# Packing the row maxima of four query tiles into one transpose in an attention and mixture-of-experts kernel

## The chip, the cores and the metric

The kernel runs on one core of one Trainium2 chip. The metric is the device time of one execution in microseconds. Five engines work at once and each takes its instructions in order: TensorE (PE in the profile, with its weight loads as PEld), VectorE (DVE), ScalarE (ACT), GpSimd (POOL) and SyncE (SP), which issues most of the DMAs. They wait for one another by semaphores.

## What is computed

One transformer layer on 32 sequences of 256 tokens with 128 features: `x + attention(layernorm(x)) + ffn(layernorm(x))`. Attention has 16 heads of 8 dimensions and is causal. The feed-forward part sends each token to 2 of 8 experts and adds a shared one.

```python
scores = jnp.einsum('bhqd,bhkd->bhqk', q, k) / math.sqrt(hd)
scores = jnp.where(causal, scores, -jnp.inf)
attn = jax.nn.softmax(scores, axis=-1)
out = jnp.einsum('bhqk,bhkd->bhqd', attn, v)
...
probs = jax.nn.softmax(xf @ w_router, axis=-1)
top_vals, top_idx = jax.lax.top_k(probs, TOP_K)
gates = top_vals / jnp.sum(top_vals, axis=-1, keepdims=True)
...
y = jnp.einsum('eth,ehd->etd', jax.nn.silu(h1) * h3, w2)
out = jnp.einsum('etd,te->td', y, cw)
out = out + jax.nn.silu(xf @ sw1) * (xf @ sw3) @ sw2
```

The softmax needs the maximum of each row of scores. That maximum, and its way into the second product of queries and keys, is what the change is about.

## The kernel before

The 32 sequences are taken as 16 groups of two, so that a group has T = 512 tokens in NT = 4 tiles of P = 128. Each engine runs one outer loop over rounds `n` from 0 to 17, and in it an inner loop over 16 beats `b`. Round `n` does the first half of attention for group `n`, the second half for group `a = n - 1` and the closing work for group `f = n - 2`. It also runs ten blocks of expert tokens, two at a time, and the routing of group `n + 4` (up to round 11, where `n + 4` is the last group). The order of the work is written out by hand: each engine's loop says at which beat it does what.

**Scores twice.** The scores are computed once with queries on the partitions (`by_query`, L1200, into the PSUM tensor `Sc`), only for their row maxima, and once with keys on the partitions (`by_key`, L1207, into `A`), for the exponential `exp_pair` (L625). VectorE takes the maxima in `row_maxima` (L930 and L931) and writes them to `mx`. PE starts the scores of a beat only when the maxima of the beat before are done, because `Sc` has one buffer.

**The way of the maxima.** The 16 heads fall into halves `c` of 8 heads. When a half's maxima are there, `split_max` (L941, L943) negates them and writes a high and a low part to `mcol`. There each of the 4 token tiles has 128 columns of its own, of which 32 are in reach of the split: column `4h + 0` of head `h` has the high part, column `4h + 1` the low part, and the rest are zero. `transpose_max` (L1222) turns the four 128x128 tiles with four transposes into the PSUM bank `M`. `copy_max` (L631) copies 32 rows of 512 columns from `M` to `mrow` on ScalarE. `rows_of_max` (L328) sends 8 rows of high parts and 8 rows of low parts by two DMAs into rows of `qst`, the stacked queries of `by_key`, so that the product itself subtracts the maximum.

**Where it stands.** Half 0 of group `n` goes at beats 8 (split) and 9 (transpose and copy) of round `n`; half 1 of group `a` at beats 0 and 1 of the next round. Their rows are needed at beat 0 and beat 8 of the second scores, some eight beats later. `M` is one bank that many steps use in a fixed order: `shared_up` at beat 2 waits for `copy_max` of beat 1, `project_qk` at beat 10 for that of beat 9.

**The work around beat 1, on ScalarE in this order:** `exp_pair` (L625), `copy_max` (L631), then for beat 2 `copy_o` (L677), `tokens_hi` (L644) and `exp_pair`. On VectorE `tokens_lo` (L960) waits for `tokens_hi`. Then follow the routing's `count_chosen`, the maxima of beat 2, `hidden_shared` (L972, L975) and `hidden_blocks` (L964, L967). L964 needs ScalarE's `tanh_blocks` (L650). On PE, `block_hidden` (L1329) of beat 3 waits for L967.

**The work around beat 9:** PE runs `transpose_max`, then `block_hidden` (L1329), which waits for VectorE's L967, then `block_tokens` (L1305) and the scores of beat 10.

At beat 0 PE also loads ten register values (`experts_of`) that say which expert's weights each block of the round takes.

Of the kernel before, what the change touches and what calls it, by code (L numbers as in the profile page):

```python
# [10 lines left out]
ACT = mybir.ActivationFunctionType  # L11
AX = mybir.AxisListType
# [3 lines left out]
P = 128  # L16
BANK = 512
NJ = 4
ROWS = P // NJ
# [5 lines left out]
def program(nc, x, wq, bq, wk, bk, wv, bv, wo, bo, w_router, w1, w3, w2, sw1, sw3, sw2, out):  # L25
# [5 lines left out]
    NC = NG // 2  # L31
    SEQS = 2
    T = SEQS * S
    NT = T // P
    QT = S // P
# [7 lines left out]
    PARTS = 4  # L43
# [29 lines left out]
    with ExitStack() as ctx:  # L73
        def sb(name, shape, dt=F32):
            return ctx.enter_context(nc.sbuf_tensor(name, shape, dt))
# [11 lines left out]
        ident, ident_r = sb("ident", [P, P]), sb("ident_r", [P, P], F32R)  # L87
# [27 lines left out]
        qst = [sb(f"qst{i}", [P, NG, T], F32R) for i in range(2)]  # L115
        kst = [sb(f"kst{i}", [P, NG, T], F32R) for i in range(2)]
        va = [sb(f"va{i}", [P, NT, H // 2, 3, HALF]) for i in range(2)]
        mx = sb("mx", [P, NC, NT, NJ, 2])
        mcol = sb("mcol", [P, NC, NT, P])
        mrow = sb("mrow", [ROWS, T])  # L120
        pt = sb("pt", [P, SLOTS, 2, 3 * P])
        oT = sb("oT", [P, NC, T])
        rec, on = sb("rec", [P, NT, H]), sb("on", [P, NT, D])
# [57 lines left out]
        Sc = ctx.enter_context(nc.psum_tensor("Sc", [P, 2, BANK], F32))  # L181
# [113 lines left out]
        def _(sp):  # L295
# [29 lines left out]
            def rows_of_max(n, c):  # L325
                sp.wait_ge(m_copied, NC * n + c + 1)
                for r in range(2):
                    sp.dma_start(qst[n % 2][MAXROW + MAXSTEP * r:P:ROWS, 2 * c:2 * c + 2, :].bitcast(F32),  # L328
                                 mrow[r:ROWS:PARTS, :]).then_inc(m_rows, 16)

            def clear_rows(b):

# [242 lines left out]
        def _(act):  # L575
# [51 lines left out]
            def copy_max(n, c):  # L627
                act.wait_ge(mT_full, NC * n + c + 1)
                if NC * n + c > 0:
                    act.wait_ge(m_rows, 32 * (NC * n + c))  # L630
                nc.scalar.activation(mrow[:], M[0:ROWS, :], ACT.Copy).then_inc(m_copied, 1)  # L631

            def exp_gap(r):
                act.wait_ge(routed, ROUTE * r + R_GAP)
# [121 lines left out]
        def _(dve):  # L756
# [169 lines left out]
            def row_maxima(n, u):  # L926
                g, s, j0 = of_pair(other_pair(u))
                dve.wait_ge(qk_scores, BEATS * n + u + 1)
                own = mx[:, g // 2, :, :, g % 2]
                nc.vector.reduce_max(own[:, QT * s, j0:j0 + 2], Sc[:, :, 0:P], AX.X).then_inc(max_done, 1)  # L930
                nc.vector.reduce_max(own[:, QT * s + 1, j0:j0 + 2], Sc[:, :, 2 * P:4 * P], AX.X).then_inc(max_done, 1)  # L931

            def split_max(n, c):
                cols = mcol[:, c, :, 0:ROWS].rearrange("p t (h r) -> p r t h", r=PARTS)
                hi, lo, src = cols[:, 0], cols[:, 1], mx[:, c].rearrange("p t j i -> p t (j i)")
                dve.wait_ge(max_done, 2 * (BEATS * n + BEATS // NC * (c + 1)))
                if n > 0:
                    dve.wait_ge(mT_full, NC * (n - 1) + c + 1)
                elif c == 0:
                    dve.wait_ge(c_mcol, 1)  # L940
                nc.vector.tensor_scalar(hi.bitcast(F32R), src, -1.0, None, ALU.mult).then_inc(m_split, 1)  # L941
                dve.wait_ge(m_split, 2 * (NC * n + c) + 1)
                nc.vector.scalar_tensor_tensor(out=lo.bitcast(F32R), in0=src, scalar=-1.0, in1=hi, op0=ALU.mult,  # L943
                                               op1=ALU.subtract).then_inc(m_split, 1)
# [163 lines left out]
        def _(pe):  # L1108
# [109 lines left out]
            def transpose_max(n, c):  # L1218
                m_free(pe, "mT", NC * n + c)
                pe.wait_ge(m_split, 2 * (NC * n + c + 1))  # L1220
                for t in range(NT):
                    last = nc.tensor.transpose(M[:, t * P:(t + 1) * P], mcol[:, c, t, :], ident[:])  # L1222
                last.then_inc(mT_full, 1)

            def pair_outputs(a, p):
                g, s, _ = of_pair(p)
# [227 lines left out]
```

## Time and profile before

| | us |
|---|---|
| median of 3 runs | 1022.78 |
| lowest and highest run | 1021.98 and 1029.91 |
| the profiled execution | 1025.34 |
| its span, first to last instruction | 1023.2 |

| engine | busy, us | share of the span |
|---|---|---|
| PE | 839.9 | 82% |
| DVE | 678.5 | 66% |
| POOL | 527.9 | 52% |
| ACT | 477.7 | 47% |

Busy time is the time in which an engine had an instruction in execution; matmuls overlap, and their ends are modelled. The mean granted clock of TensorE over the span is 0.91 of its full speed. A timeline row gives the start and the duration in us of one instruction or of some merged ones (xN), and in square brackets how long the engine was idle just before and what released it. "issue" there means that the profile shows nothing that the engine waited for.

### The profile page before, as it was taken

To read this page: it belongs to the slowest core of one execution; us is meant where nothing else is said; L and a number is where in the kernel's file an instruction comes from. 1 tells how busy PE (TensorE), PEld (TensorE's weight loads), DVE (VectorE), ACT (ScalarE), POOL (GpSimd) and SP (SyncE) were. 2 spreads that over 40 slices of the span, in tenths; PEclk is the share of its full clock that TensorE was granted. 3 is DMA by queue.
4 is the path that set the end of the run, shared out by engine and by line. 5 is a ranking of instruction groups with operands and counts; after the bars stand their busy time and mean duration, and the time that the engine had idled before them with its cause. 6 is when DMAs were issued, how large, how long until landed. Compare 5 with 4: busy or idle time off the path is not lost.

```text
span 1023.2 us, 22379 instructions
## 1 busy us (share of the span) xinstructions
PE 839.9 (82%) x7800; PEld 643.4 (63%) x7800; DVE 678.5 (66%) x1975; ACT 477.7 (47%) x838; POOL 527.9 (52%) x637
## 2 busy tenths in 40 slices
PE   3112688889889999998899989998899899989893
PEld 3112566667667676767676767777677667766652
DVE  6435476777687777777787767777776566666413
ACT  1101134555455555554455545555555455645530
POOL 3456543756465656564556656474653435343520
PEclk9555698999899999999999989999999799999966
DMA  7301131323224251515233333333241405051103
GB/s 203 88 29 53 49 95 55 94 67 88 76 70 94 62 135 43 138 53 139 62 89 87 94 89 90 96 84 101 64 110 45 126 9 146 18 124 33 31 25 99
DMA packets 103819, 83.27 MB, mean 81 GB/s; under 512 B 13919, under 2 KB 86757, under 8 KB 103712
## 3 DMA queue, kind: packets, MB, share of 16 engines
q1 hardware_dynamic: 94496, 64.92, 24.9%
q0 software_dynamic: 9216, 16.94, 5.3%
q8 instruction: 65, 1.06, 0.5%
q14 instruction: 42, 0.34, 0.1%
HBM read 31.30 MB, written 25.33 MB: 55 GB/s over the span
## 4 chain that ended last, share of the span: by engine, by line
PE 45%; DVE 28%; issue 11%; POOL 9%; ACT 4%; DMA 2%; SPq 1%; DVEq 0%; POOLq 0%; ACTq 0%
PE A L1207 6%; PE Sc L1214 6%; PE Bk L1341 6%; DVE mx L931 4%; POOL byexp L448 4%; PE Y L1244 4%; DVE bhid L967 3%; DVE bhid L964 3%; PE M L1290 3%; PE Bk L1329 3%; DVE mx L930 2%; PE Bk L1319 2%; POOL ychoice L458 2%; PE Bk L1320 2%; PE Bk L1321 2%
## 5 line engine op out<-in xcount | busy, mean ns | idle before, releaser
L474 POOL TENSOR_SCALAR_AFFINE_SELECT pt<-pt 128x512 f32<-128x512 f32 x256 | 164.9, 645 | 334.8 <-ACT pt L625 334.5
L625 ACT ACTIVATE pt<-A 128x768 f32<-128x768 f32 x256 | 207.9, 812 | 120.3 <-PE A L1207 117.5
L458 POOL DMA_INDIRECT ychoice<-ysb,yidx x160 | 158.0, 987 | 47.0 <-issue 40.9
L930 DVE TENSOR_REDUCE mx<-Sc 128x2 f32<-128x256 f32 x256 | 107.7, 421 | 110.6 <-PE Sc L1214 110.1
L931 DVE TENSOR_REDUCE mx<-Sc 128x2 f32<-128x512 f32 x256 | 174.2, 680 | 0.0
L1207 PE MATMUL A<-qst,kst 32*128 32x256 f32 x1024 | 134.1, 339 | 22.2 <-DVE mx L931 13.6
L448 POOL DMA_INDIRECT byexp<-xn,slot_u x128 | 125.0, 977 | 48.4 <-issue 32.2
L1200 PE MATMUL Sc<-kst,qst 32*128 32x256 f32 x1024 | 132.7, 338 | 7.1 <-DVE mx L931 5.3
L1214 PE MATMUL Sc<-later,ident_r 128*128 128x256 f32 x512 | 133.6, 344 | 0.0
L1207 PEld LDWEIGHTS A<-qst,kst 32*128 32x128 f32 x1024 | 81.6, 192 | 79.1 <-issue 64.0
L1244 PE MATMUL Y<-pt,va 128*32 128x256 f32 x1024 | 87.3, 406 | 18.0 <-issue 15.6
L1214 PEld LDWEIGHTS Sc<-later,ident_r 128*128 128x128 f32 x512 | 79.4, 195 | 36.0 <-issue 3.6
L1341 PE MATMUL Bk<-w2s,bhT 128*128 x640 | 88.0, 282 | 0.3 <-ACT bhT L656 0.3
L650 ACT ACTIVATE bhid<-Bk 128x512 f32<-128x512 f32 x80 | 47.8, 598 | 84.7 <-PE Bk L1321 84.7
L1200 PEld LDWEIGHTS Sc<-kst,qst 32*128 32x128 f32 x1024 | 78.8, 190 | 11.1 <-DVE mx L931 6.2
L960 DVE TENSOR_TENSOR xglo<-Bk,xghi 128x256 fp32r<-128x256 f32 x80 | 34.0, 424 | 77.7 <-ACT xghi L644 75.9
L656 ACT ACTIVATE bhT<-Bk 128x512 f32<-128x512 f32 x80 | 47.8, 597 | 75.3 <-PE Bk L1329 73.1
L1341 PEld LDWEIGHTS Bk<-w2s,bhT 128*128 128x128 f32 x640 | 81.8, 197 | 1.8 <-issue 0.5
L964 DVE SCALAR_TENSOR_TENSOR bhid<-bhid,Bk 128x512 f32<-128x512 f32 x80 | 54.6, 682 | 27.2 <-ACT bhid L650 27.0
L1319 PE MATMUL Bk<-w13hi,xghi 128*128 x160 | 67.4, 421 | 1.8 <-ACT ysb L662 1.8
L1329 PE MATMUL Bk<-ident,bhid 128*128 128x128 f32 x320 | 51.1, 282 | 19.0 <-DVE bhid L967 18.5
L1320 PE MATMUL Bk<-w13lo,xghi 128*128 x160 | 64.4, 402 | 0.0
(195 smaller groups left out, 1618.9 us busy)
## 6 DMA issues: line engine op xcount, KB each, us to landing
xgb<-byexp SPq DMA_DIRECT2D x160, 65.0 KB
qst<-qkhi SPq DMA_DIRECT2D x64, 128.0 KB
kst<-qkhi SPq DMA_DIRECT2D x64, 128.0 KB
yl<-ychoice SPq DMA_DIRECT2D x32, 256.0 KB
qst<-qklo SPq DMA_DIRECT2D x32, 128.0 KB
kst<-qklo SPq DMA_DIRECT2D x32, 128.0 KB
res<-in_L_attn_x SPq DMA_DIRECT2D x16, 256.0 KB, 3.0
out<-res SPq DMA_DIRECT2D x16, 256.0 KB, 2.3
```

The costliest lines, as they stand in the source:

```text
L448: nc.gpsimd.indirect_dma_start(out=byexp[r // BATCH][:], in_=xn[r % 2][:, t, :], in_offset=None, out_offset=bass.IndirectOffsetOnAxis(ap=s ...
L458: nc.gpsimd.indirect_dma_start(out=ychoice[:], in_=ysb[k % 2][:, u, :], in_offset=None, out_offset=bass.IndirectOffsetOnAxis(ap=yidx[n % 2 ...
L474: nc.gpsimd.affine_select(out=diag, in_=diag, compare_op=ALU.is_ge, fill=0.0, base=0, pattern=[[0, 2], [0, 2], [1, P]], channel_multiplier ...
L625: nc.scalar.activation(pt[:, p % SLOTS], A[:, :, 0:3 * P], ACT.Exp, scale=SCALE).then_inc(exp_done, 1)
L930: nc.vector.reduce_max(own[:, QT * s, j0:j0 + 2], Sc[:, :, 0:P], AX.X).then_inc(max_done, 1)
L931: nc.vector.reduce_max(own[:, QT * s + 1, j0:j0 + 2], Sc[:, :, 2 * P:4 * P], AX.X).then_inc(max_done, 1)
L1200: nc.tensor.matmul(Sc[:, i, qt * S:(qt + 1) * S], qst[n % 2][head, g, s * S + qt * P:s * S + (qt + 1) * P], kst[n % 2][head, g, s * S:(s + ...
L1207: return nc.tensor.matmul(o[:, 0:2] if kt else o[:, 0:3:2], kst[a % 2][head, g, s * S + kt * P:s * S + (kt + 1) * P], qst[a % 2][head, g, ...
L1214: last = nc.tensor.matmul(Sc[:, i].rearrange("p (c k) -> p c k", k=P)[:, 0:4:3], ident_r[:], later[:].unsqueeze(1).broadcast_to([P, 2, P]) ...
L1244: nc.tensor.matmul(o.rearrange("p (c q) -> p c q", q=P), v, pr[:, 0:3:2], start=(i == 0 and s == 0), stop=False)
L1319: nc.tensor.matmul(Bk[:, u, :], hi, whi, start=True, stop=False)
L1341: last = nc.tensor.matmul(Bk[:, 0, u * D:(u + 1) * D], bhT[:, (NH * u + hh) * P:(NH * u + hh + 1) * P], w, start=(hh == 0), stop=(hh == NH ...
```

## The change

The maxima of all four tiles of a half are packed side by side: 32 columns of high parts, 32 of low parts, 64 columns that stay zero. One transpose turns the stack, so that the token tile is now part of the row number and not of the column. The copy takes 64 rows of 128 columns in place of 32 rows of 512. Each of the two DMAs reads 32 rows of 128 values in place of 8 rows of 512; the bytes stay the same, 16 KB each. `mx` has its axes in the order head, group, tile, so that the split reads and writes 32 contiguous columns. `mcol` shrinks from 1024 to 256 columns per partition, and with it the one clearing of it at the start.

```diff
-        mx = sb("mx", [P, NC, NT, NJ, 2])
-        mcol = sb("mcol", [P, NC, NT, P])
-        mrow = sb("mrow", [ROWS, T])
+        mx = sb("mx", [P, NC, NJ, 2, NT])
+        mcol = sb("mcol", [P, NC, PARTS, ROWS])
+        mrow = sb("mrow", [2 * ROWS, P])
...
-                                 mrow[r:ROWS:PARTS, :]).then_inc(m_rows, 16)
+                                 mrow[ROWS * r:ROWS * (r + 1), :]).then_inc(m_rows, 16)
...
-                nc.scalar.activation(mrow[:], M[0:ROWS, :], ACT.Copy).then_inc(m_copied, 1)
+                nc.scalar.activation(mrow[:], M[0:2 * ROWS, 0:P], ACT.Copy).then_inc(m_copied, 1)
...
-                own = mx[:, g // 2, :, :, g % 2]
-                nc.vector.reduce_max(own[:, QT * s, j0:j0 + 2], Sc[:, :, 0:P], AX.X).then_inc(max_done, 1)
-                nc.vector.reduce_max(own[:, QT * s + 1, j0:j0 + 2], Sc[:, :, 2 * P:4 * P], AX.X).then_inc(max_done, 1)
+                own = mx[:, g // 2, :, g % 2]
+                nc.vector.reduce_max(own[:, j0:j0 + 2, QT * s], Sc[:, :, 0:P], AX.X).then_inc(max_done, 1)
+                nc.vector.reduce_max(own[:, j0:j0 + 2, QT * s + 1], Sc[:, :, 2 * P:4 * P], AX.X).then_inc(max_done, 1)
...
-                cols = mcol[:, c, :, 0:ROWS].rearrange("p t (h r) -> p r t h", r=PARTS)
-                hi, lo, src = cols[:, 0], cols[:, 1], mx[:, c].rearrange("p t j i -> p t (j i)")
+                hi, lo = mcol[:, c, 0], mcol[:, c, 1]
+                src = mx[:, c].rearrange("p j i t -> p (j i t)")
...
-                for t in range(NT):
-                    last = nc.tensor.transpose(M[:, t * P:(t + 1) * P], mcol[:, c, t, :], ident[:])
-                last.then_inc(mT_full, 1)
+                nc.tensor.transpose(M[:, 0:P], mcol[:, c].rearrange("p r m -> p (r m)"), ident[:]).then_inc(mT_full, 1)
```

## Rows read from the trace of the kernel before

**Rows 1.** The page's chain that ended last: shares of the span by engine.
```profile
PE 45%; DVE 28%; issue 11%; POOL 9%; ACT 4%; DMA 2%; SPq 1%; DVEq 0%; POOLq 0%; ACTq 0%
```

**Rows 2.** Groups by line: line, engine, operation, count | busy us, mean ns | idle before.
```profile
L662 ACT ACTIVATE ysb<-Bk 128x256 f32<-128x256 f32 x80 | 30.7, 384 | 59.7 <-PE Bk L1341 39.0 <-DMA ychoice<-ysb,yidx 20.7
L1222 PE MATMUL M<-ident,mcol 128*128 128x128 f32 x128 | 21.8, 298 | 0.0
L631 ACT ACTIVATE mrow<-M 32x512 f32<-32x512 f32 x32 | 18.8, 587 | 6.5 <-PE M L1222 5.1
L943 DVE SCALAR_TENSOR_TENSOR mcol<-mx,mcol 128x32 fp32r<-128x32 f32 x32 | 8.2, 256 | 1.1
L596 ACT ACTIVATE lg<-M 128x32 f32<-128x32 f32 x12 | 2.4, 198 | 7.7 <-PE M L1131 6.9 <-issue 0.9
```

**Rows 3.** Timeline of beat 9 in round 5: start us, us, instruction.
```profile
404.55 0.69 DVE L967 TENSOR_TENSOR bhid<-bhid,Bk 128x512 f32<-128x512 f32 x1
404.65 0.60 PE L1222 MATMUL M<-ident,mcol 128*128 128x128 f32 x4
405.29 0.59 ACT L631 ACTIVATE mrow<-M 32x512 f32<-32x512 f32 x1
405.29 0.66 PE L1329 MATMUL Bk<-ident,bhid 128*128 128x128 f32 x4
```

**Rows 4.** Timeline of beats 1 to 3 in round 4, in which groups are routed.
```profile
323.74 0.81 ACT L625 ACTIVATE pt<-A 128x768 f32<-128x768 f32 x1 [0.84 <-PE A L1207]
323.97 0.60 PE L1222 MATMUL M<-ident,mcol 128*128 128x128 f32 x4
324.61 0.59 ACT L631 ACTIVATE mrow<-M 32x512 f32<-32x512 f32 x1
325.10 0.57 ACT L677 ACTIVATE oT<-Y 128x512 f32<-128x512 f32 x1
325.34 0.38 PE L1207 MATMUL A<-qst,kst 32*128 32x256 f32 x2 [0.55 <-DVE mx L931]
325.97 0.42 DVE L960 TENSOR_TENSOR xglo<-Bk,xghi 128x256 fp32r<-128x256 f32 x1 [0.78 <-ACT xghi L644]
328.44 0.60 ACT L650 ACTIVATE bhid<-Bk 128x512 f32<-128x512 f32 x1 [1.02 <-PE Bk L1321]
329.52 0.68 DVE L964 SCALAR_TENSOR_TENSOR bhid<-bhid,Bk 128x512 f32<-128x512 f32 x1
330.98 0.66 PE L1329 MATMUL Bk<-ident,bhid 128*128 128x128 f32 x4 [0.57 <-DVE bhid L967]
```

**Rows 5.** The same wait of beat 3 in the first and the last such round.
```profile
220.48 0.66 PE L1329 MATMUL Bk<-ident,bhid 128*128 128x128 f32 x4 [0.47 <-DVE bhid L967]
...
710.11 0.66 PE L1329 MATMUL Bk<-ident,bhid 128*128 128x128 f32 x4 [0.37 <-DVE bhid L967]
```

**Rows 6.** Timeline, beats 2 and 3 of round 9, which begins at half clock.
```profile
601.63 0.60 ACT L650 ACTIVATE bhid<-Bk 128x512 f32<-128x512 f32 x1 [1.01 <-PE Bk L1321]
602.26 0.69 DVE L964 SCALAR_TENSOR_TENSOR bhid<-bhid,Bk 128x512 f32<-128x512 f32 x1
```

**Rows 7.** Timeline of PE: the first and the last long pause at beat 0 or 1.
```profile
160.20 0.58 PE L1207 MATMUL A<-qst,kst 32*128 32x256 f32 x2 [1.84 <-issue]
...
914.09 1.08 PE L1244 MATMUL Y<-pt,va 128*32 128x256 f32 x8 [2.41 <-issue]
```

**Rows 8.** Windows: stretch, its length, busy us (instructions) of PE, PEld, DVE, ACT, POOL, then PE's clock, DMA share, GB/s.
```profile
376.00:378.60 2.60, 1.54 (x26) 1.11 (x27) 0.17 (x3) 0.47 (x2) 0.00 (x0) 1.00 0.94 303
593.30:599.80 6.50, 6.42 (x47) 4.89 (x48) 2.19 (x8) 2.84 (x5) 2.35 (x3) 0.50 0.34 79
```

**Rows 9.** DMA of the maxima: page's queue row, an issue, and the scores that need it.
```profile
q1 hardware_dynamic: 94496, 64.92, 24.9%
568.54 1.11 SPq L328 DMA_DIRECT2D qst<-mrow  x2
589.02 0.39 PE L1207 MATMUL A<-qst,kst 32*128 32x256 f32 x2 [0.36 <-DVE mx L931]
```

## The prediction

> **What bounds the kernel now.** I read the chain of waits first. PE holds 45% of it, DVE 28%, "issue" 11%, ACT 4% [rows 1]: PE and DVE hand the path to one another inside every beat, so no total of busy time says what a shorter instruction is worth. The groups by line give the most that can be taken away [rows 2]: L1222 is 21.8 us of PE and L631 18.8 us of ACT, 2% of the span each. So I went to the timeline around both places where the changed steps stand, beat 9 and beat 1, in all rounds, and asked of each what PE and DVE wait for next.
>
> Beat 9 looks alike in all 16 rounds. In round 5 the four transposes start at 404.65 and end at 405.25; the next matmuls, L1329, start at 405.29 [rows 3]. The chain puts PE on the path here. But L1329 needs DVE's L967, which ends at 404.55 + 0.69 = 405.24, just as late. The transposes lie in the shadow of L967.
>
> Beat 1 differs by round. In round 4, at full clock, PE goes on to the scores of beat 2 at 325.34, after 0.55 us of waiting for DVE's L931 [rows 4]. So PE isn't late here. ACT is: exponential until 324.55, copy of the maxima from 324.61, copy of `oT` from 325.10, and DVE's L960 has waited 0.78 us when it starts at 325.97. From there DVE has no pause until its L967, and PE waits 0.57 us for that at L1329 in beat 3. This is a path on which `copy_max` stands. It holds in the rounds that run beat 1 at full clock and still route a group, because the routing keeps DVE busy: rounds 2, 4, 5, 6, 8, 10 and 11. Their seven waits at L1329 are 0.47, 0.57, 0.48, 0.47, 0.59, 0.48 and 0.37 us [rows 4, 5].
>
> In the other rounds the path runs elsewhere. Where the round begins at half clock (1, 3, 7, 9, 13, 15), PE itself is late: in round 9 ACT's L650 ends at 602.23, bound by PE's L1321, and L964 starts at 602.26, right behind it [rows 6]. Without routing (12, 14), DVE waits for L650 as well.
>
> **Three transposes fewer, 32 times.** Four take 0.60 us, one about 0.27 to 0.30 (mean 298 ns) [rows 2, 3], so three are worth 0.33 us at full clock and about twice that at half. At beat 9 they are hidden by L967: 0. If L967 came sooner, they would cost up to 0.33 us in each of 16 rounds, 5.3 us. At beat 1 PE waits afterwards for L931, which doesn't move: 0. What is late next is the end of the transposes as the start of `copy_max`: they end at 324.57, and would end at about 324.24, so that the exponential alone holds ACT (to 324.55). ACT starts an instruction some 0.10 us ahead of the reported end of the one before (`oT` at 325.10, the copy before it ends at 325.20 [rows 4]), so the copy can start at 324.46 and not at 324.61: 0.15 us, at least 0.06 if it waits for 324.55.
>
> **The copy, 512 to 128 columns.** 128 columns out of PSUM are in no row. The nearest are 32 columns at 198 ns and 256 at 384 ns [rows 2]; the straight line between them gives 278 ns for 128. Against 587 ns that is 0.31 us; the two rows bound it at 0.20 and 0.39. The larger number of partitions I cost at nothing: the 256-column row has all 128 of them.
>
> Together ACT is 0.15 + 0.31 = 0.46 us earlier at `oT` in beat 1, and so is L960. The chain behind it may follow until another wait ends last. L964 needs L650, which ends at 329.04 and so leaves 0.48 us. The PE wait at L1329 caps it. The gain is 0.46 us in six rounds and 0.37 in the seventh: 6 x 0.46 + 0.37 = 3.1 us. With the low bounds (0.06 + 0.20 = 0.26) it is 7 x 0.26 = 1.8 us; with the high ones the seven waits cap it at their sum, 3.4 us. At beat 9 the shorter copy gives nothing: ACT's next step waits for L1329. If it were not so covered, it would be worth 0.31 x 16 = 5.0 us.
>
> **Splits and maxima.** L930 and L931 write two values each, as before: 0. L941 and L943 handle 32 columns either way, now contiguous. L943 has a mean of 256 ns [rows 2]; between no change and two operations 0.04 us faster each, at beat 8 of 16 rounds, 0 to 1.3 us. I take 0, since 32 columns are near the smallest operation there is. The smaller clearing of `mcol` on POOL at the start isn't on the path: 0.
>
> **The DMAs.** 8 pieces of 2 KB become 32 pieces of 512 bytes, in 64 issues: 1536 packets more. The queue's 94496 packets took 24.9% of 16 engines over 1023.2 us [rows 9], 43 ns each, so the new ones take 66 us of one engine, or 0.13 us of all 16 per half. An issue at 568.54 is needed at 589.02 [rows 9], 20 us later, which hides even ten times that: 0. The ceiling without cover would be 32 x 0.13 = 4.2 us. The Trainium skill (DMA: Bandwidth & Descriptors, table at the top) puts the line rate at 512 bytes and more, and calls transfers under 64 KB dominated by descriptors; it speaks against cutting these 16 KB into more pieces, and gives the same 0 as long as the 20 us stand.
>
> **The clock.** Less work for PE could delay the rise of a half-clock stretch. In round 9 the clock is 0.50 (1.2 GHz) from 593.3 to 599.8 with PE busy for 6.42 of 6.50 us [rows 8], and the three transposes in it are about 0.66 us of that work. Were the rise as much later, it would cost half of it, 0.33 us, in six rounds: 2.0 us. I take 0 and keep 2.0 for the range. The Trainium skill (TensorE: Matmul & The Clock Gate, part 4, PE-mode transpose) says that transposes don't count as activity for the clock; by that rule the cost is 0 whatever the rows allow, and no row of this trace can show it, since the transposes always stand among matmuls.
>
> **The sum.** -3.1 us against the profiled execution of 1025.34 (span 1023.2, 2.1 us around it), so 1022.2. That execution was 2.6 us above the median of 1022.78; the same difference from the median gives 1019.7 us, 0.3% faster. A measurement of this kernel can tell about 1% from no change.
>
> **The rivals.**
>
> *The pauses at beat 0 move, for the worse.* In the eight odd rounds PE stands 1.13 to 3.54 us at beat 0 or 1 with nothing named as releaser, 16.2 us in all, 2.0 on average [rows 7]. It stands behind the loading of register values, while the DMA engines are 94% busy in such a stretch, the first of the two windows of [rows 8]. After a pause the clock may be at half: in six of the eight. The price of that is at most half of 6.5 us, 3.2 us. The change takes 12 of PE's timed instructions out of each round, and what is fetched or loaded when shifts against the DMAs. From 1019.7 to 1% slower (1033.0) takes 13.3 us, at 5.2 us each three more rounds with pause and half clock: 1035. For: the trace has this pause in each odd round and in no even one, so a small thing decides it, and the runs of before spread over 8 us. Against: the work around it is unchanged. Chance 0.05.
>
> *The same, for the better.* Two such rounds fewer give 1009.3, more than 1% faster. Chance 0.08.
>
> *The path is PE's after all.* The chain names L1222 at beat 9. If PE were what is late in every round, each removed transpose would count: 0.33 x 2 x 10 rounds and, at half clock, 0.33 x 6 + 0.66 x 6, 12.5 us in all: 1010.3. Against it stand the ends 405.24 and 405.25 and the wait for L931. Chance 0.05.
>
> *It does nothing that shows.* The head start of ACT is lost because another step of ACT or DVE in beat 2 waits for something else; 1022.8. Against: ACT has no pause between `copy_max` and the start of L960's input, and DVE none behind it. Chance 0.17. The forecast itself has the remaining 0.65.
>
> **Range and chances.** The forecast's own terms run from 1019.7 - 0.3 - 1.3 = 1018 to 1019.7 + 1.3 + 2.0 = 1023. One round with a pause and half clock gained or lost is 5.2 us, and one more pause alone 2.0. Taken both ways around 1019.7 this gives 1012.5 to 1026.9, and holds the case without effect: 1012.5 to 1027. Faster by over 1%: 0.08 + 0.05, less what of these falls short of 1012.6, so 0.12. Slower by over 1%: 0.05. Within 1%: 0.83.
>
> **What would show it.** L1222 has 32 instructions, not 128. L631 takes about 0.28 us. At beat 1 of a routing round at full clock DVE waits 0.3 us and not 0.78 at L960, PE's wait at L1329 in beat 3 shrinks to 0.1 us, and the scores of beat 2 start as far after L931 as before, PE waiting 0.9 us for them. At beat 9 L1329 still starts 0.05 us behind L967, and L656 no sooner. The issue of the DMAs stays near 0.6 us each. It would be wrong if the pauses at beat 0 fall elsewhere or are longer, if half-clock rounds change in number, or if L964 waits for L650 earlier than the rows say.

## The result: 0.7% slower

The changed kernel takes 1029.63 us (median, 1022.02 to 1036.97); the kernel before, run beside it, 1022.53 (1014.49 to 1032.03). The ratio is 1.0073, with a 95% interval of 1.0052 to 1.0094. That is 7 us more where 3 us less was forecast, outside the forecast range and with the other sign, though still within 1%. All times below are medians of all executions, while the ratios leave out those that are over 1.5% above the fastest of their kernel, so a ratio can be lower than the median beside it suggests.

The profiled execution of the changed kernel took 1027.39 us with a span of 1025.3; PE's mean clock was 0.912 against 0.910. The first group are the edited steps by line, as in [rows 2] (L1221 is L1222 of before, L1327 is L1329). The columns are count, busy us, mean ns and idle time before.

```profile
L1221 PE MATMUL M<-ident,mcol 128*128 128x128 f32 x32 | 9.6, 301 | 0.0
L631 ACT ACTIVATE mrow<-M 64x128 f32<-64x128 f32 x32 | 8.3, 261 | 1.1 <-PE M L1221 0.4
L943 DVE SCALAR_TENSOR_TENSOR mcol<-mx,mcol 128x32 fp32r<-128x32 f32 x32 | 7.4, 230 | 1.1
L662 ACT ACTIVATE ysb<-Bk 128x256 f32<-128x256 f32 x80 | 30.7, 384 | 61.4 <-PE Bk L1339 36.6 <-DMA ychoice<-ysb,yidx 24.8
```

And the queue of SP's DMAs on the page, as in [rows 9]:

```profile
q1 hardware_dynamic: 96032, 64.92, 24.9%
```

Each edit costs what it was given. PE's work fell by 12 us (21.8 to 9.6), ACT's copy from 587 to 261 ns, the queue has 1536 packets more and the same 24.9%. One row is off: ACT's copy of results, L662, now waits 24.8 us for the scatter of results, where it waited 20.7 [rows 2].

The next rows are the timeline of beats 1 to 3 in round 4, which answers to [rows 4]; the columns are start, duration, instruction and, in brackets, the idle time before it and its releaser.

```profile
322.77 0.27 PE L1221 MATMUL M<-ident,mcol 128*128 128x128 f32 x1
323.24 0.26 ACT L631 ACTIVATE mrow<-M 64x128 f32<-64x128 f32 x1
323.40 0.58 ACT L677 ACTIVATE oT<-Y 128x512 f32<-128x512 f32 x1
324.03 1.28 POOL L468 TENSOR_TENSOR res<-res,bo_b 128x512 f32<-128x512 f32 x1
324.14 0.38 PE L1207 MATMUL A<-qst,kst 32*128 32x256 f32 x2 [0.88 <-DVE mx L931]
324.29 0.42 DVE L960 TENSOR_TENSOR xglo<-Bk,xghi 128x256 fp32r<-128x256 f32 x1 [0.29 <-ACT xghi L644]
324.63 0.71 DVE L805 CAST topf<-topi 128x32 f32<-128x32 uint32 x1
325.26 0.15 DVE L806 TENSOR_TENSOR gap<-top 128x4 f32<-128x4 f32 x1
329.78 0.66 PE L1327 MATMUL Bk<-ident,bhid 128*128 128x128 f32 x4 [0.59 <-DVE bhid L967]
```

The forecast's signs are there: DVE waits 0.29 us at L960 and no longer 0.78, and PE waits 0.88 us for the scores of beat 2. But PE's wait in beat 3 is 0.59 us, as before (0.57); in rounds 2, 5, 6, 8 and 10 it is unchanged too, within 0.01 us. The head start of ACT is gone by then, and the row in which it goes is L805. It is a cast of 32 values per partition, and it takes 0.71 us. In the kernel before, it took 0.23:

```profile
325.23 1.28 POOL L468 TENSOR_TENSOR res<-res,bo_b 128x512 f32<-128x512 f32 x1
326.31 0.23 DVE L805 CAST topf<-topi 128x32 f32<-128x32 uint32 x1
```

Put beside the end of GpSimd's addition L468, both agree. The addition ends at 326.51 before and at 325.31 after, the cast at 326.54 and 325.34, 0.03 us later each time. The cast starts earlier and waits, inside its own row, for GpSimd. L960, which also runs beside the addition, takes 0.42 us in both kernels, so not every DVE instruction is held.

Where the 7 us come from these rows don't say. To find it I cut both traces at each start of `copy_max` (beat 1 and beat 9). At full clock the pieces are equal, 26.02 us before and 26.01 after in round 4 from beat 1 to beat 9. The pauses at beat 0 are in the same odd rounds and sum to 16.6 us against 16.2 [rows 7]. One candidate is beats 1 to 9 of rounds 3, 7 and 11, in which DVE also makes the tables of the next four rounds. These two executions alone can't settle it: they differ by 2.1 us and not by 7, the three stretches give 1.5 us of that, and between 159 and 930 us the changed kernel even has less half clock, 41 us against 48. The clearest difference between them is in round 7. These are windows of that stretch in the changed kernel and of a part of it, then of the same in the kernel before, with columns as in [rows 8]:

```profile
484.00:516.30 32.30, 27.61 (x230) 19.83 (x228) 25.37 (x73) 13.69 (x26) 17.63 (x20) 0.84 0.19 57
504.50:507.80 3.30, 3.30 (x30) 1.90 (x29) 2.44 (x6) 1.11 (x3) 0.91 (x1) 0.50 0.12 40
```

```profile
486.30:516.00 29.70, 25.88 (x233) 19.12 (x231) 23.79 (x72) 14.05 (x26) 17.04 (x19) 0.93 0.20 60
505.50:508.80 3.30, 2.96 (x38) 2.08 (x37) 3.23 (x9) 1.68 (x3) 1.47 (x2) 1.00 0.12 40
```

In round 7 the changed kernel falls to half clock (0.50, 1.2 GHz) a second time, at beat 6, 24 us behind the pause. The kernel before doesn't: 1.00 at the same beats. Yet what PE does there is the same. In both it has just waited 1.25 us for DVE's L954 and 0.34 us for L967.

### The profile page after: what moved, and what is told of

Same layout as the page of the kernel before. It is cut to its first block, busy times and chain, and to the rows that moved or that the text cites. A ratio compares the mean times of both kernels' runs of the same rounds, so it can differ in the third digit from the quotient of the medians.

```text
span 1025.3 us, 22187 instructions
## 1 busy us (share of the span) xinstructions
PE 828.1 (81%) x7704; PEld 629.2 (61%) x7704; DVE 683.2 (67%) x1975; ACT 465.3 (45%) x838; POOL 527.3 (51%) x637
## 3 DMA queue, kind: packets, MB, share of 16 engines
q1 hardware_dynamic: 96032, 64.92, 24.9%
q8 instruction: 65, 1.06, 0.4%
## 4 chain that ended last, share of the span: by engine, by line
PE 44%; DVE 27%; issue 12%; POOL 9%; ACT 5%; DMA 3%; SPq 1%; DVEq 0%; POOLq 0%; ACTq 0%
PE A L1207 6%; PE Sc L1214 5%; PE Bk L1339 5%; POOL byexp L448 5%; DVE mx L931 4%; PE Y L1242 4%; DVE bhid L967 3%; PE M L1288 3%; DVE bhid L964 3%; PE Bk L1327 3%; DVE mx L930 2%; PE Bk L1317 2%; PE Bk L1318 2%; PE Bk L1319 2%; DVE res L992 2%
## 5 line engine op out<-in xcount | busy, mean ns | idle before, releaser
L1207 PE MATMUL A<-qst,kst 32*128 32x256 f32 x1024 | 133.7, 338 | 28.4 <-DVE mx L931 20.8
L448 POOL DMA_INDIRECT byexp<-xn,slot_u x128 | 124.9, 976 | 48.4 <-issue 32.1
L960 DVE TENSOR_TENSOR xglo<-Bk,xghi 128x256 fp32r<-128x256 f32 x80 | 34.0, 424 | 69.8 <-ACT xghi L644 69.0
L1327 PE MATMUL Bk<-ident,bhid 128*128 128x128 f32 x320 | 51.7, 285 | 23.9 <-DVE bhid L967 23.8
```

The costliest lines, as they stand in the source:

```text
L448: nc.gpsimd.indirect_dma_start(out=byexp[r // BATCH][:], in_=xn[r % 2][:, t, :], in_offset=None, out_offset=bass.IndirectOffsetOnAxis(ap=s ...
L1207: return nc.tensor.matmul(o[:, 0:2] if kt else o[:, 0:3:2], kst[a % 2][head, g, s * S + kt * P:s * S + (kt + 1) * P], qst[a % 2][head, g, ...
```

## Experiments on the packed kernel: what brings the time back

All ratios are to the kernel before, run beside the experiment. Three kernels each give one part of the change back, a fourth gives back nothing but the old addresses of what lies behind the edited tiles.

**Four transposes again**, of the packed stack, into all four quarters of M; the copy still takes the first quarter.

```
+    for t in range(NT):
+        last = nc.tensor.transpose(M[:, t * P:(t + 1) * P], mcol[:, c].rearrange(...), ident[:])
```

> The changed kernel, but the packed stack is turned four times, into all four quarters of the bank; the copy still takes the first quarter, so the output is the same. PE does as much as before the change and has as many instructions. If the lost time comes from PE (less activity after the pause at beat 0 and so a later rise of the clock, or instructions that stand elsewhere in its stream), the ratio to the kernel before falls from 1.007 to 1.000. If it comes from the copy, the DMAs or the place of the buffers, it stays at 1.007.

1024.12 us, ratio 1.002 (0.999 to 1.005).

**The copy as wide as before**, `M[0:64, :]` into an `mrow` of 512 columns:

> The changed kernel, but the copy on ScalarE takes all 512 columns of the bank for 64 rows into a wider mrow, of which the DMAs send the first 128. L631 takes 0.59 us again and not 0.26. If the lost time comes from what follows ScalarE's earlier steps (its head start at beat 1, the cast L805 that then takes 0.71 us), the ratio falls to 1.000. If not, it stays at 1.007; L805 falls back to 0.23 us in both cases.

1028.19 us, 1.0045 (1.0012 to 1.0078). L805 doesn't fall back to 0.23 us, as was expected "in both cases": with one transpose the copy still starts 0.17 us earlier, and the cast takes 0.38 to 0.40 us in most routing rounds (0.61 in round 1). The two parts of the head start show one by one in this row: 0.41 or 0.42 us where only the transposes are fewer (`old_one_b1` below), 0.54 where only the copy is shorter (`four`), 0.71 with both.

**Few, large DMA pieces**: the issues send 8 rows of 2 KB from a cleared tile, so no maximum is subtracted.

> The changed kernel, but the two DMAs of a half send 8 rows of 2 KB from a buffer that is cleared once, in place of 32 rows of 512 bytes. The row maxima are therefore not subtracted and the output is another. 1536 packets fewer. If the finer DMAs delay others (the weights' table of beat 0, instructions, the stacks), the ratio falls to 1.000; if not, it stays at 1.007.

1029.54 us, 1.0054 (1.0017 to 1.009).

**The later tiles at their old addresses**, by an unused tile of 4608 bytes behind `mrow`:

> The changed kernel with an unused buffer of 4608 bytes per partition behind mrow, so that every later buffer lies where it lay before the change. If the time hangs on where buffers lie, the ratio falls to 1.000. If not, it is a plain repetition of the changed kernel and shows 1.007, with a fresh profile of it.

1031.53 us, 1.005 (1.0012 to 1.0089).

The length of the copy, the size of the pieces and the addresses bring nothing back that these runs can tell. Of the four edits only the transposes do. So 32 pieces of 512 bytes cost no more here than 8 of 2 KB (1.0073 and 1.0054). The Trainium skill (DMA: Bandwidth & Descriptors, table at the top) names 512 bytes as the smallest transfer at line rate, and the runs agree.

Which of the two places counts? Three kernels ask it, the first from the packed side (four transposes in beat 1 only), two from the old side (one transpose instead of four in one of the beats). These two don't compute the layer: the maxima of three tiles aren't turned, and what stands in their place is left over or the first tile's.

> The changed kernel, with four transposes instead of one in beat 1 alone (beat 9 keeps one). With four at both places it took 1024.1 us beside 1022.9 us, with one at both 1028.2 to 1031.5. If the work right behind the pause is what counts for the clock: 1022 to 1026 us, and no stretch at half clock in beats 5 to 7 of rounds 3, 7 and 11. If it is beat 9, or if the 1024.1 were chance: 1027 to 1032 us.

1022.63 us, 1.0004 (0.9973 to 1.0034).

> The kernel before, with one transpose instead of four in beat 1: the maxima of three tiles' second half are not turned, what stands in their place is left over, all else is as before. Theory: three transposes fewer on PE right behind the pause at beat 0 shift what follows against the moments at which the clock changes, and cost about 4 us (the packed kernels with one transpose there took 1.0045 to 1.0073 of the kernel before, those with four 1.000 and 1.002): 1025 to 1029 us. Rival, the loss is elsewhere in the change: 1020 to 1024 us.

1026.09 us, 1.0033 (0.9999 to 1.0068).

> The kernel before, with one transpose instead of four in beat 9; ScalarE copies the first tile's maxima four times, so three tiles get the first's. By the theory of beat 1 there is no loss here: 1021 to 1024 us, or 1 to 2 us less for the shorter PE work of that beat. If it is the transposes anywhere that count: 1025 to 1029 us.

1021.25 us, 1.0007 (0.9973 to 1.0041).

The runs point to beat 1, right behind the pause. Over all executions the four kernels with one packed transpose in beat 1 (the changed one, `wide`, `few`, `pad`) average 5.7 us more than the two packed kernels with four there (95% interval 3.8 to 7.6). Taking the three alone out of the old kernel costs 0.3%, with an interval that just touches none. The profiles show a place. This is the time from `copy_max` in beat 1 to that in beat 9, in us, at the three rounds named above, from the one profiled execution of each (the copy starts 0.17 us earlier in a beat with one transpose, so the sums of kernels with one in a single beat are off by up to 0.5 us):

| kernel | transposes in beats 1, 9 | round 3 | round 7 | round 11 | sum |
|---|---|---|---|---|---|
| before | 4, 4 | 28.8 | 29.7 | 30.4 | 88.9 |
| four | 4, 4 | 28.4 | 29.5 | 28.2 | 86.1 |
| four_b1 | 4, 1 | 28.7 | 29.6 | 28.5 | 86.7 |
| old_one_b9 | 4, 1 | 28.8 | 28.6 | 29.9 | 87.3 |
| after | 1, 1 | 28.4 | 32.3 | 29.7 | 90.4 |
| wide | 1, 1 | 32.1 | 30.1 | 32.0 | 94.2 |
| few | 1, 1 | 28.4 | 30.3 | 32.1 | 90.8 |
| pad | 1, 1 | 32.2 | 32.1 | 32.1 | 96.4 |
| bias4 (below) | 1, 1 | 33.3 | 32.1 | 32.1 | 97.6 |
| old_one_b1 | 1, 4 | 30.3 | 30.4 | 29.0 | 89.6 |

Six kernels with one transpose in beat 1 average 93.2 us, four with four 87.2: 6 us, about the size of the loss (5 us without `bias4`). The bulk of it is clock: in these stretches the six have 19.8 us at half clock on average (17.7 without `bias4`), the four 7.2. A fall to half clock over 12 us behind beat 1, as in round 7 above, comes in 13 of the 18 stretches of the six and in 2 of the 12 of the four (`four_b1` round 7, where none was expected, and `old_one_b9` round 11). These are windows of the stretch of round 3, in `four` and in `pad`:

```profile
269.30:297.80 28.50, 24.07 (x233) 17.61 (x231) 23.84 (x73) 13.78 (x26) 17.15 (x21) 1.00 0.15 44
```

```profile
269.90:302.10 32.20, 27.61 (x230) 19.78 (x228) 25.33 (x73) 13.63 (x25) 17.60 (x20) 0.84 0.13 39
```

Two cautions. A single sum is no forecast of a time: the kernel with the largest, `bias4`, has a median of 1022.17 us, and its profiled execution of 1032.85 us was its longest. And `bias4` too has one transpose in beat 1 and the pauses, yet its mean is 5.9 us (2.9 to 8.9) below that of the changed kernel, of which its rows explain some 3. So one transpose in beat 1 goes with the loss but isn't enough for it. With `bias4`, `old_one_b1` and `old_one_b9` counted in, the difference between one and four is 4.5 us (2.7 to 6.3). Why three transposes behind the pause should decide about the clock over 20 us later isn't shown. They may be missing as activity, or their absence may only move the later waits in time. The Trainium skill (TensorE: Matmul & The Clock Gate, part 4, PE-mode transpose) says that a transpose doesn't count as busy time of PE in the way that a matmul does, which speaks for the second; no run here tells the two apart.

## Experiment: the lock in beat 2

GpSimd's addition of the bias to the residual goes from beat 1 to beat 4 in the changed kernel.

```
-                    if b == 1 and pairs:
-                        residual(a)
+                    if b == 4 and pairs:
+                        residual(a)
```

> The changed kernel, with GpSimd's addition of the output bias to the residual (1.28 us) moved from beat 1 to beat 4. Theory, the head start of ScalarE is lost because DVE's cast of the routing's top values (0.23 us alone, 0.71 us in the changed kernel) stands until that addition ends: the cast takes 0.23 us again, PE's wait for the hidden values in beat 3 of the routing rounds falls from 0.59 us to 0.1 to 0.3 us, 2 to 3 us less than the changed kernel. Rival, the cast is slow for another reason: it stays at 0.7 us and nothing moves. The scatter of the pauses can hide 3 us in the total, so the rows decide.

1022.17 us, 0.9975 (0.9948 to 1.0002). The timeline of beats 1 to 3 in round 4:

```profile
326.54 0.42 DVE L960 TENSOR_TENSOR xglo<-Bk,xghi 128x256 fp32r<-128x256 f32 x1 [0.29 <-ACT xghi L644]
326.88 0.17 DVE L805 CAST topf<-topi 128x32 f32<-128x32 uint32 x1
326.96 0.16 DVE L806 TENSOR_TENSOR gap<-top 128x4 f32<-128x4 f32 x1
327.81 0.64 POOL L474 TENSOR_SCALAR_AFFINE_SELECT pt<-pt 128x512 f32<-128x512 f32 x1 [1.52 <-ACT pt L625]
327.88 0.59 DVE L819 CAST sofar<-added 128x8 fp32r<-128x8 f32 x1
331.58 0.66 PE L1327 MATMUL Bk<-ident,bhid 128*128 128x128 f32 x4
```

The cast takes 0.17 us, and PE's wait in beat 3 is 0.13 us at most in rounds 2, 4, 5, 6, 8 and 10. The stretch from beat 1 to beat 9 took 26.01 to 26.03 us in rounds 2, 4, 5, 6, 8 and 10 of the changed kernel and takes 25.55 to 25.57 us here: 0.45 to 0.47 us less in each, where the prediction had summed 0.46 for the head start. A second cast, L819, now runs into GpSimd's mask: 0.59 us where it took 0.17, ending 0.02 us behind it. So the blocking isn't tied to L468. The Trainium skill (SBUF — State Buffer, section "SBUF: two separate sides") describes it: DVE's instructions in a two-port mode and GpSimd's share a port pair, held for a whole instruction, and the later one waits. Both rows agree, with 0.71 and 0.59 us for casts that take 0.17 alone; that these casts run in such a mode no row says.

## Experiments: the pause at beat 0

```
-        tab_e = [sb(f"tab_e{i}", [P, BLOCKS], I32) for i in range(2)]
+        tab_e = [sb(f"tab_e{i}", [P, BATCH * 16], I32) for i in range(2)]
-                    tab_e[b % 2][0:1, PER * i:PER * (i + 1)], engines=[PE_ENGINE], ...
+                    tab_e[b % 2][0:1, 16 * i:16 * i + PER], engines=[PE_ENGINE], ...
```

> The changed kernel, with the table from which PE reads its ten expert numbers per round laid out with 64 bytes per round instead of 40. PE stands 1.2 to 3.3 us behind that read in each odd round (16.6 us in the profile) and 0 to 0.3 us in the even ones. In the odd rounds the 40 bytes begin at an odd multiple of 8 bytes, in the even ones at a multiple of 16. Theory A, the pause comes from where the slice begins: every round looks like an even one, the 16.6 us go, and of the 44 us at half clock between 159 and 819 us most too (worth some 20 us): about 993 us. Theory B, the pause comes with the traffic of that moment or with something else of odd rounds: the pauses stay, 1026 to 1031 us.

999.73 us, 0.9761 (0.9718 to 0.9803).

> The kernel before, with the same table layout. Theory A: about 989 us. Theory B: 1020 to 1025 us. Against the run of the changed kernel with this table: if what the change lost lies in the pauses and in the half clock behind them, the loss of 7 us shrinks with them to between -3 and +1 us; if it lies elsewhere, the difference stays at +5 to +9 us.

998.22 us, 0.9741 (0.9706 to 0.9776).

And in `shift8` the packed kernel keeps its 40 bytes per round but begins the table 8 bytes later:

> The changed kernel, with the table of expert numbers begun 8 bytes later: now the slices of the even rounds begin at an odd multiple of 8 bytes, those of the odd rounds at a multiple of 16. If the pause comes with the start of the slice: 1 to 3.5 us in rounds 2, 4 ... 14 and none in the odd ones. If it comes with something else of odd rounds: it stays there.

1018.33 us (one execution). PE's waits over 0.9 us at beat 0 or 1, first five of the eight of the changed kernel (rounds 1, 3, 5, 7 and 11), then five of the seven of `shift8` (rounds 2, 4, 6, 8 and 12):

```profile
160.09 0.58 PE L1207 MATMUL A<-qst,kst 32*128 32x256 f32 x2 [1.61 <-issue]
265.68 1.08 PE L1242 MATMUL Y<-pt,va 128*32 128x256 f32 x8 [2.38 <-issue]
375.88 0.64 PE L1242 MATMUL Y<-pt,va 128*32 128x256 f32 x8 [1.36 <-issue]
480.79 1.08 PE L1242 MATMUL Y<-pt,va 128*32 128x256 f32 x8 [1.25 <-issue]
...
702.37 1.08 PE L1242 MATMUL Y<-pt,va 128*32 128x256 f32 x8 [3.34 <-issue]
```

```profile
211.41 0.72 PE L1242 MATMUL Y<-pt,va 128*32 128x256 f32 x8 [2.41 <-issue]
322.68 0.64 PE L1242 MATMUL Y<-pt,va 128*32 128x256 f32 x8 [1.83 <-issue]
429.33 0.64 PE L1242 MATMUL Y<-pt,va 128*32 128x256 f32 x8 [1.24 <-issue]
537.02 0.64 PE L1242 MATMUL Y<-pt,va 128*32 128x256 f32 x8 [1.08 <-issue]
...
751.27 1.08 PE L1242 MATMUL Y<-pt,va 128*32 128x256 f32 x8 [2.29 <-issue]
```

The pause moves from rounds 1, 3, 5, 7 ... to rounds 2, 4, 6, 8 ... with the 8 bytes, and with 64 bytes per round it is gone (at most 0.42 us, 1.4 in all instead of 16.6). It hangs on where the slice begins. Going with it are most stretches at half clock between 159 and 930 us, 41 us of them in the changed kernel and 10 in `slots_new`. That is 30 us off the changed kernel and 24 off the one before, by an edit of a table. Theory A holds, but its 993 and 989 us were 7 and 9 us too low: in the changed kernel the pauses are 15 us of the gain, and 31 us less of half clock are worth 15 at most, not 20.

With the pause gone the packed kernel stands 1.5 us above the old one and not 7 above (by means 1.8 us, interval -1.5 to 5.0, against 6.1, 3.4 to 8.8). That is a little above the -3 to +1 expected if the loss lies in the pauses, and the intervals overlap. The stretches of rounds 3, 7 and 11 say the same more clearly: with 64 bytes per round the five kernels with one transpose in beat 1 average 87.8 us and the four with four 88.9, so what separated them by 6 us is gone with the pause. The larger part of the loss needed it. But 3 us less was forecast, and the lock is still in these two.

## Experiments: with pause and lock gone

Both edits in both kernels:

> The changed kernel with both edits: 64 bytes per round in the table of expert numbers, and GpSimd's bias addition in beat 4. With the bias addition in beat 4 alone the stretch from beat 1 to beat 9 of a routing round at full clock fell from 26.01 to 25.56 us, in all seven that ran at full clock or would have. Theory, the two add up: 7 rounds x 0.45 us below the 999.7 us of the changed kernel with the new table, 996.6 us. Rival, the gain is given back in the next beats: 999 to 1000 us.

996.40 us, 0.9763 (0.972 to 0.9806).

> The kernel before with both edits. In it DVE's cast took 0.23 us, of which 0.06 us at most is the lock, so the bias addition's place should matter by 0 to 0.5 us: 997.5 to 998.5 us beside the 998.2 us of the kernel before with the new table. The changed kernel with both edits then stands 1 to 3 us below it, which is what the prediction gave the change. If the prediction's sum is wrong beyond the lock, the two are equal or the changed one is slower.

996.25 us, 0.9738 (0.9699 to 0.9778).

Still equal. From beat 1 to beat 9 the packed one is ahead, 25.52 to 25.57 us against 26.00 to 26.03 in each of rounds 2, 4, 5, 6, 8, 9 and 10, 3.3 us in all. From beat 9 to the next beat 1 it falls behind, by 0.47, 0.79, 0.62, 0.01 and 0.58 us in rounds 9 to 13, 2.5 us in all. (The two profiled executions differ by 8.2 us the other way, 994.04 against 1002.22; 5.5 of that lie ahead of beat 1 of round 2.) The place is beat 11, where PE waits for L662, and L662 for the scatter. Rounds are numbered here as in [rows 3]; the expectations below count those of beat 11 one higher, so their rounds 10 to 14 are 9 to 13 here, and their 12 to 15 are 11 to 14. Round 13 of `both_old`, its timeline and then the DMA queues over the two microseconds from 2.3 us behind the start of `copy_max` (packets, MB, share of 16 engines):

```profile
819.64 0.59 ACT L631 ACTIVATE mrow<-M 32x512 f32<-32x512 f32 x1
820.45 0.99 POOL L458 DMA_INDIRECT ychoice<-ysb,yidx  x1 [0.16 <-issue]
821.75 0.98 POOL L458 DMA_INDIRECT ychoice<-ysb,yidx  x1 [0.30 <-issue]
824.09 0.38 ACT L662 ACTIVATE ysb<-Bk 128x256 f32<-128x256 f32 x1 [1.06 <-DMA ychoice<-ysb,yidx]
```

```profile
q0 software_dynamic: 64, 0.13, 21.0%
q1 hardware_dynamic: 71, 0.05, 9.3%
```

The same two views of round 13 of `both_new`:

```profile
812.96 0.99 POOL L458 DMA_INDIRECT ychoice<-ysb,yidx  x1 [0.16 <-issue]
814.26 0.97 POOL L458 DMA_INDIRECT ychoice<-ysb,yidx  x1 [0.30 <-issue]
817.73 0.38 ACT L662 ACTIVATE ysb<-Bk 128x256 f32<-128x256 f32 x1 [2.19 <-DMA ychoice<-ysb,yidx]
818.36 0.49 PE L1318 MATMUL Bk<-w13hi,xghi 128*128 x1 [0.56 <-ACT ysb L662]
```

```profile
q0 software_dynamic: 62, 0.13, 17.3%
q1 hardware_dynamic: 138, 0.06, 12.9%
q8 instruction: 1, 0.02, 3.5%
```

Two things differ. SP's gathers of the next round's rows (in q1) come earlier, since SP is done with the maxima sooner. And one packet of the instruction queue q8, 16 KB, lies beside the scatter; two of the scatter's 64 packets are late. At 3.5% of 16 engines over 2 us that packet takes 1.1 us of one engine, and L662's wait is longer by as much. I took the gathers first: they now wait for the result that L662 writes (`sp.wait_ge(y_copied, NP * (n - 1) + 3)` ahead of the first).

> The changed kernel with the new table and the bias addition in beat 4, and SP's gathers of the next round's rows held until the third pair's result of this round is copied. In the changed kernel these gathers are issued some 0.6 us earlier (SP is done with the maxima sooner), and ScalarE's copy of that result waits 2.2 us instead of 1.1 for a scatter of results that lands beside them; PE then waits 0.26 to 0.57 us in beat 11 of rounds 10 to 14. Theory, it is the meeting of gathers and scatter: that wait of ScalarE falls to 1.1 us or less, PE's wait in beat 11 goes, 993 to 995 us beside 996.4. Rival, the scatter is late on its own or the gathers come too late for the next round: the wait stays, or beat 1 of the next round waits for the gathers, 996 to 1005 us.

993.78 us, 0.9711 (0.9676 to 0.9746).

> The kernel before with the same three edits. Its gathers were later already, its wait for the scatter 1.1 us: 995 to 997 us. If both theories hold (DVE's lock in beat 2, the gathers in beat 9), the changed kernel stands 2 to 3 us below it, and that difference is the one the prediction gave.

1001.00 us, 0.9782 (0.9742 to 0.9822).

> The changed kernel with the new table and the bias addition in beat 4, and four transposes instead of one in beat 9 alone; the gathers are not held. ScalarE's copy starts some 0.35 us later, SP's gathers too. Theory, what is lost from beat 9 on hangs on the earlier gathers and on nothing else: ScalarE's waits for the scatter fall from 24.0 us in the profile to 20 to 21 as in all kernels with four there, 994 to 996 us. Rival: they stay at 23 to 25 us.

995.28 us, 0.972 (0.9679 to 0.9761).

The gathers aren't the cause. The 993.78 us lie where the theory put them, but by luck: in `hold_new` the gathers are issued 4 us later, after L662, and L662 still waits 1.7 to 2.2 us in rounds 9, 10, 11 and 13 (22.5 us in all rounds, against 24.0). `hold_old` is 4 us above its forecast. `four_b9` contradicts me too: with four transposes in beat 9 its waits are 25.0 us, not 20 to 21. What fits is q8. Take rounds 5 to 13 of `before`, `after`, `slots_old`, `both_new`, `hold_new` and `four_b9`. In the 24 in which a q8 packet lies 2.3 to 3.8 us behind the start of `copy_max`, L662's wait is 1.48 us or more; in the 30 others it is 0.85 to 1.36 us, but for three with 1.44 to 1.51. In the same rounds of all other kernels it is 1.44 us or more in 55 of 59 with such a packet and 1.34 or less in 63 of 67 without. In the old kernel these are rounds 6 to 8, in the changed one rounds 9 to 13. It has 12 instructions fewer on PE per round, so the loads of its program may fall elsewhere. The last pair moves the loads by idle transposes at the very start of PE's program, where PE waits for its first tokens:

```
+            for _ in range(24):
+                nc.tensor.transpose(Bk[:, 0, 0:P], wraw[:, 0, :], ident[:])
```

> The changed kernel with the new table and the bias addition in beat 4, and 24 transposes of a weight more at the very start, where PE waits over 4 us for the first tokens. They do no work: they move every later instruction of PE back by 48 places in its program. The change took 192 instructions out of PE's program, 12 per round. Theory, ScalarE's copy in beat 11 waits 1.6 to 2.4 us in rounds 10 to 14 because an instruction load (queue q8, one packet of 16 KB) meets the scatter of results there, 2.3 to 3.3 us after the maxima's copy: it now comes some 2.5 us earlier in each round and misses that scatter, the waits of those five rounds fall to 1.0 to 1.5 us, 2 to 4 us in all: 993 to 995 us beside 996.4. Rival, the scatter is slow for another reason: waits as before, 996 to 997 us.

994.06 us, 0.9712 (0.9665 to 0.9759).

> The kernel before with the same two edits, and 48 such transposes at the start, 96 places. In it the instruction loads lay 3.8 us before the maxima's copy and 7.4 us behind it in rounds 12 to 15. Theory: they come some 5 us earlier, the second one meets the scatter in these rounds, and ScalarE waits 1.6 to 2.4 us there instead of 1.04: 2 to 4 us slower than the 996.3 us, 998 to 1000 us. Rival: nothing but the start changes, 996 to 997 us.

996.71 us, 0.9732 (0.9681 to 0.9783).

`nudge_old` shows the waits that were expected. L662's in rounds 11 to 14 are 1.55, 1.80, 2.27 and 2.29 us, where `both_old` has 0.87, 1.04, 1.06 and 1.04. Its round 13, the same two views:

```profile
819.80 0.39 ACT L662 ACTIVATE ysb<-Bk 128x256 f32<-128x256 f32 x1 [2.27 <-DMA ychoice<-ysb,yidx]
820.44 0.49 PE L1320 MATMUL Bk<-w13hi,xghi 128*128 x1 [0.65 <-ACT ysb L662]
```

```profile
q0 software_dynamic: 62, 0.13, 20.4%
...
q8 instruction: 1, 0.02, 4.5%
```

The edit lies 800 us ahead of this wait and has no other tie to it that these views show than the places of the instructions: the cause of the long waits is shown. But the kernel isn't 2 to 4 us slower, although L662 waits 25.2 us for the scatter over all rounds instead of 20.5. `nudge_new` missed its aim. The loads lie beside the scatter in eight rounds instead of five and L662 waits 25.6 us instead of 24.0, yet its time is the 994.06 us of the forecast, by luck. So the mechanism is sure and its worth in the total isn't: it is below what these runs can separate.

What remains is the packing itself with pause and lock gone. Over the three pairs (`both`, `hold`, `nudge`) the packed kernels average 3.2 us less (95% interval 0.9 to 5.5). Most of that comes from the pair `hold`, in which the old kernel has two pauses of 1.8 and 1.2 us at beat 0 whose cause is open; without it the difference is 1.0 us (3.5 less to 1.6 more). Packing gains 0.46 us in beats 1 to 3 of a routing round, and whether it keeps any of that to the end isn't settled.

## Why the prediction was wrong, step by step

- **The costs of the edits** were right. One transpose is 0.27 us at full clock. The copy was estimated at 278 ns and takes 258 (median) or 261 (mean); DVE's splits stayed near their size (L943 230 ns instead of 256); the DMAs cost nothing, as `few` confirms.
- **Beat 9 at nothing** was right for PE and ACT: in round 5 L1327 starts 0.05 us behind the end of L967, as in [rows 3], and PE waits 0.36 us instead of working for 0.33.
- **The head start** was right in size and wrong in its way to the end. The first step that failed, by which the forecast gain of 3.1 us is missing, is "From there DVE has no pause until its L967". DVE has no idle time there, but it has an instruction whose duration is a wait, and it ended with GpSimd's L468 in the kernel before too, 0.03 us apart. I had read DVE's row and not POOL's beside it. The rival "does nothing that shows" named just this, a step of DVE in beat 2 that waits for something else, and got 0.17. With L468 elsewhere the predicted 0.46 us per round appeared between beats 1 and 9.
- **The transposes in beat 1 and the clock at nothing** is the second step that failed, and the one from which the loss comes as far as the runs show. PE's own wait did swallow the transposes at full clock, 0.88 us instead of 0.55. Yet in rounds with a pause they stand right behind it, and kernels without them take 5 to 6 us more in beats 1 to 9 of rounds 3, 7 and 11, with 10 to 13 us more at half clock. I had priced a later rise of the clock right behind the pause (2.0 us, taken as 0), and not a second fall over 20 us later, at waits that are there before and after. What brings that fall stays open, and `bias4` shows that the missing transposes alone don't.
- **The pauses.** The rival for the worse had the sign, and a chance of 0.05 for a full 1%. Its mechanism, longer or more pauses, isn't what happened: 16.6 us against 16.2, in the same eight rounds. But most of the loss seems to need them; without them the two kernels are 1.5 us apart, within their scatter. That the time lies only 2.6 us outside the range is no credit to the sum: none of its gain came.
- **Places of instructions.** The prediction said that 12 timed instructions fewer per round shift what is loaded when, but tied that to the pause alone. It is L662's wait for the scatter that follows them (24.8 us after, 20.7 before), at a price in the total that isn't shown.

## What to carry to other kernels

Where DVE's instruction is longer than its own shape explains, look at GpSimd's row for one that ends at the same moment: a busy DVE can be a waiting one, and a head start dies there. Ask of every pause "with nothing named" what is common to the rounds that have it. Here it was the first byte of a slice, and moving it was worth 24 to 30 us in a kernel where the planned change was worth 3. And when a change below 1% moves the clock, settle the pauses first and then compare the two kernels.

The fastest version is the packed kernel with the table at 64 bytes per round and GpSimd's addition in beat 4, with the gathers held (993.78 us) or the start padded (994.06): 2.9% less than the kernel before. The runs don't separate either from the same kernel without the third edit (996.40).

## What the runs showed of the hardware

- Loading ten register values for PE from SBUF held it 1.0 to 3.9 us in 86 of 87 rounds in which the 40 bytes began at an odd multiple of 8 bytes from the table's start (0.36 us in one, round 1 of `old_one_b1`), and 0 to 0.8 us in 210 of 213 in which they began at a multiple of 16. The other three are 1.1, 1.2 and 1.8 us, in rounds 1 to 3 of `nudge_old` and `hold_old`.
- A 32-column cast of DVE took 0.17 us alone and 0.71 beside a 1.28 us addition on GpSimd (up to 1.11, in round 1 of `slots_new`), the longer the earlier it started; an 8-column one 0.17 and 0.59 beside a mask. Each of the long ones ended 0.02 to 0.04 us behind GpSimd's instruction.
- Where one 16 KB packet of the instruction queue lay beside a scatter, two of its 64 packets came late, and the wait for it was 1.1 us longer. When the packet comes changes with the number of instructions ahead in PE's program: 96 more at the start moved it onto the scatter in rounds 11 to 14. In the kernel with 12 fewer per round it is there in rounds 9 to 13, in the one before in rounds 6 to 8.
- The same waits of PE (1.25 and 0.34 us) were followed by half clock in one kernel and by none in the other.
